# Graph attention layer with residual: the residual x is added by accumulating DMA instead of a GpSimd addition

## The diff under test

For blocks 0 to 14 the four `x_res` loads on SyncE and the single GpSimd addition go. In the place of the addition GpSimd issues four transfers of 128 x 256 floats (128 KB) that add x into `y` in SBUF while they move. ScalarE's row sums now wait for these four. The last block still loads `x_res`.

```diff
@@ sync engine @@
-                load_x(0, 0)
                 with sp.Fori(0, NAH - 1) as ah:
...
-                    sp.wait_ge(s_sq, 2 * RT * ah + RT)
-                    load_x(ah, 1)
                     store(ah, 0)
                     sp.wait_ge(s_p, 2 * GB * ah + 2 * GB)
                     load_rows(ah + 1, 1)
-                    sp.wait_ge(s_sq, 2 * RT * ah + 2 * RT)
-                    load_x(ah + 1, 0)
                     store(ah, 1)
@@ gpsimd @@
-                def residual(e):
+                def residual(ah, r_, e):
 
                     pool.wait_ge(s_g, 4 * e + 12)
-                    pool.wait_ge(s_xr, 16 * RT * e + 16 * RT)
-                    nc.gpsimd.tensor_tensor(y[:], y[:], x_res[:], ALU.add).then_inc(s_y, 1)
+                    for u in range(RT):
+                        pool.dma_start(y[:, u, :], x_t[ah // 2, ah % 2, r_, u], accum_op=ALU.add).then_inc(s_y, 16)
...
-                            residual(t - 1)
+                            residual(ah if r_ == 1 else ah - 1, 1 - r_, t - 1)
@@ scalar @@
-                        act.wait_ge(s_y, e + 1)
+                        act.wait_ge(s_y, 16 * RT * e + 16 * RT)
@@ vector, last block @@
-                dve.wait_ge(s_xr, 16 * RT * NB)
+                dve.wait_ge(s_xr, 16 * RT)
```

## The computation

```python
Wh = X @ W.T                                  # X: 8192 x 256, W: 256 x 256
s_i, s_j = Wh @ r_src, Wh @ r_dst
e = s_i[:, None] + s_j[None, :]               # 8192 x 8192
e = jnp.where(e >= 0, e, 0.2 * e)
e = jnp.where(A == 0, -jnp.inf, e)            # A: int32, 8192 x 8192, sparse
attention = jax.nn.softmax(e, axis=1)
g = jax.nn.gelu(attention @ Wh, approximate=False)
out = layernorm(x + g, axis=-1)               # eps 1e-5, no scale or bias
```

## Where the time went without the edit

| what | value |
|---|---|
| time, median of 3 (lowest to highest) | 1662.57 us (1662.44 to 1663.69) |
| span of the profiled execution | 1658.4 us |
| PE busy | 1572.9 us (95%) |
| DVE busy | 1528.0 us (92%) |
| ACT busy | 1177.3 us (71%) |
| POOL busy | 435.6 us (26%) |
| queue q0 (issued by POOL): packets, MB, share of 16 engines | 270336, 134.25, 62.3% |
| queue q1 (issued by SP): packets, MB, share of 16 engines | 26032, 29.67, 5.8% |
| chain that ended last | PE 81%, DMA 6%, issue 6%, DVE 3%, ACT 3% |
| `x_res` loads | 64 transfers of 128 KB, 2.3 us from issue to landing |

### Profiler output for the unedited kernel

The page is one execution under the profiler, slowest core; times in us unless marked ns, Lnnn a source line. Parts: engine busy times, 40 slices in busy tenths (PEclk is TensorE's granted clock), DMA queues, the critical chain, the costliest instruction groups (busy, mean ns, idle before and its releaser), DMA issues.

```text
span 1658.4 us, 37778 instructions
## 1 busy us (share of the span) xinstructions
PE 1572.9 (95%) x12685; PEld 1548.5 (93%) x12685; DVE 1528.0 (92%) x1916; ACT 1177.3 (71%) x1527; POOL 435.6 (26%) x615
## 2 busy tenths in 40 slices
PE   5869999999999999999999999999999999999996
PEld 3659999999999999999999999999999999999996
DVE  2669999999999999999999999999999999999996
ACT  2556777777776777777676776777677777767773
POOL 1002223223232321323232223232332132323221
PEclk9999999999999999999999999999999999999998
DMA  6237766877667685867677686867768686776751
GB/s 106 98 80 104 102 84 90 127 93 120 90 93 111 92 122 76 128 82 111 98 107 103 81 128 82 127 85 106 108 92 126 80 127 83 99 110 96 106 77 38
DMA packets 296416, 164.36 MB, mean 99 GB/s; under 512 B 11440, under 2 KB 290224, under 8 KB 296368
## 3 DMA queue, kind: packets, MB, share of 16 engines
q0 software_dynamic: 270336, 134.25, 62.3%
q1 hardware_dynamic: 26032, 29.67, 5.8%
HBM read 289.67 MB, written 8.42 MB: 180 GB/s over the span
## 4 chain that ended last, share of the span: by engine, by line
PE 81%; DMA 6%; issue 6%; DVE 3%; ACT 3%; POOL 0%; SPq 0%; DVEq 0%; POOLq 0%; ACTq 0%
PE acc L650 27%; PE acc L660 27%; PE acc L653 27%; DMA Pw<-in_x 6%; DVE Pw L509 3%; ACT P_hi L420 2%; PE acc L608 0%; DVE P_lo L519 0%; ACT gates L347 0%; SPq L189 0%; DMA R_row<-w_rows 0%; DMA w_rows<-w_in 0%; DVEq L509 0%; POOL adj_in L250 0%; PE acc L619 0%
## 5 line engine op out<-in xcount | busy, mean ns | idle before, releaser
L650 PE MATMUL acc<-WV_hi,P_hi 128*128 (+1 forms) x4096 | 1009.2, 284 | 37.8 <-ACT P_hi L420 37.8
L653 PE MATMUL acc<-WV_lo,P_hi 128*128 (+1 forms) x4096 | 1006.8, 283 | 0.0
L650 PEld LDWEIGHTS acc<-WV_hi,P_hi 128*128 128x128 f32 x4096 | 781.2, 191 | 42.1 <-issue 30.4
L420 ACT CAST P_hi<-Pw 128x1024 fp32r<-128x1024 f32 x512 | 536.0, 1047 | 370.4 <-DVE Pw L509 213.9
L653 PEld LDWEIGHTS acc<-WV_lo,P_hi 128*128 128x128 f32 x4096 | 779.5, 190 | 0.0
L509 DVE SCALAR_TENSOR_TENSOR Pw<-R_row,X,gatesT 128x512 f32<-128x512 f32 x1024 | 748.1, 782 | 2.5 <-DMA R_row<-w_rows 2.5
L519 DVE TENSOR_TENSOR P_lo<-Pw,P_hi 128x1024 fp32r<-128x1024 f32 x512 | 626.7, 1224 | 50.9 <-ACT P_hi L420 48.6
L660 PE MATMUL acc<-WV_hi,P_lo 128*128 (+1 forms) x4096 | 581.4, 285 | 0.8 <-DVE P_lo L519 0.8
L250 POOL DMA_DIRECT2D adj_in<-in_adj x512 | 329.2, 650 | 903.6 <-ACT gates L347 889.9
L347 ACT ACTIVATE gates<-adj_in 128x1024 uint8<-128x1024 bf16 x512 | 536.8, 1048 | 33.3 <-DMA adj_in<-in_adj 24.9
L660 PEld LDWEIGHTS acc<-WV_hi,P_lo 128*128 128x128 f32 x4096 | 533.2, 191 | 1.0 <-DVE P_lo L519 1.0
(11 more groups left out here) (58 smaller groups left out, 264.1 us busy)
## 6 DMA issues: line engine op xcount, KB each, us to landing
adj_in<-in_adj POOLq DMA_DIRECT2D x512, 256.0 KB, 5.3
Pw<-in_x SPq DMA_DIRECT2D x32, 256.0 KB
x_res<-in_x SPq DMA_DIRECT2D x64, 128.0 KB, 2.3
out<-y SPq DMA_DIRECT2D x64, 128.0 KB, 6.0
R_row<-w_rows SPq DMA_DIRECT2D x16, 256.0 KB, 6.8
w_in<-in_L_gnn_W SPq DMA_DIRECT2D x1, 256.0 KB, 2.7
w_rows<-w_in SPq DMA_DIRECT2D x1, 32.0 KB, 2.1
r_in<-in_L_gnn_r SPq DMA_DIRECT2D x1, 2.0 KB, 2.7
```

Of the source, the lines that this page charges most:

```text
L420: nc.scalar.copy(P_hi[:, u % 2], Pw[u][:]).then_inc(s_hi, 1)
L650: nc.tensor.matmul(acc[r_][:, v, 0:HC], P_hi[:, u % 2, par, bass.ts(v, P)], WV_hi[:, k, :], start=(first and u == 0 and par == 0), stop=False)
L653: nc.tensor.matmul(acc[r_][:, v, 0:FOUT], P_hi[:, u % 2, par, bass.ts(v, P)], WV_lo[:, k, :], start=False, stop=False)
```

## Timing with the edit

New time over old: 0.971, so faster.

The changed kernel takes 1614.47 us (median of four, 1613.34 to 1618.34) against 1662.74 us (1662.44 to 1663.69) for the kernel before: ratio 0.971, 95% interval 0.9696 to 0.9724, so 48 us or 2.9% faster.

The account below looks back on a forecast made before the run. Away from the block ends TensorE was taken to bound the kernel. About 2.3 us won at each residual made 35 us in all (upper bound 50 us), giving a forecast of 1628 us, range 1612 to 1650.

Parts of the forecast that it names:

- The cause: At each of 15 residuals GpSimd's addition of 2.41 us stops VectorE about 2.7 us; TensorE runs dry nearly 2 us.
- The loads: The x_res loads on SyncE lay off the path, so removing them gives nothing.
- The issues on GpSimd: Four more issues by GpSimd at each residual, about 2.6 us, cost TensorE nothing, like those of an adjacency load.
- The landing: Transfers queue behind an adjacency load landing after 5.3 us; row sums, at least 14 us after last gelu, find the sum.
- the way to a loss that it named: Transfers land over 4 us after ScalarE wants them in every block: some 60 us more than won, about 1690; slower 0.08.
- The size: Over the whole kernel 35 us can be won, predicted time 1628 us; faster by over 0.2% had chance 0.86.
- the loss for each residual: Residuals come 94.3 us apart, 768 matmuls need about 92 us, so about 2.3 us can be won at each.
- The other bound of the prediction: Upper bound from one block: 28 matmuls of 0.12 us are 3.3 us for each residual, 50 us for 15.

## Looking back

### Why the prediction was right

**The cause.** The residual's addition on GpSimd held VectorE. At 14 of the 15 residuals one of VectorE's weight instructions (those that make `Pw`), normally 0.75 us, was held for about as long as the addition lasted (2.7 us against 2.4): four of them took 5.47 us where they take 2.73 us after the change. At the first residual it was the instruction that makes `P_lo`, normally 1.23 us:

```profile
247.01 3.44 DVE L519 TENSOR_TENSOR P_lo<-Pw,P_hi 128x1024 fp32r<-128x1024 f32 x1
```

TensorE, with only small buffers ahead of it, ran dry for about 2 us at 13 of the 15 residuals, and behind 10 of these 13 its clock fell to about half for some 3 us. With the addition left out altogether and nothing in its place the kernel took 1615.7 us, with the accumulating transfers 1614.5 us, with the addition 1662.7 us. So the addition was the whole 48 us, and the transfers cost nothing that can be measured. An addition of the same size whose result nobody needs, put into the changed kernel, brought 35 us back.

**Reading and writing.** A copy of 128x768 floats on GpSimd, which reads one operand and writes one, lengthened VectorE's four weight instructions from 2.73 to between 3.31 and 3.44 us, and a fill of the same area, which only writes, left them at 2.74 us. The Trainium skill, page "SBUF — State Buffer", section "Who interferes with whom", says that a VectorE instruction with two inputs in SBUF contends with a GpSimd instruction that reads SBUF, and not with one that only writes. The runs agree: the weight instruction has two such inputs (`R_row` and the gates), and so has the one that makes `P_lo`. The same section of the Trainium skill says that the order of issue decides which of the two waits. The starts of the rows do not bear that out: the held weight instruction starts at 805.94 us and the addition, which is not held, at 806.45. The copy has two lengths, 0.82 us at eight residuals and 1.34 us at seven, so there it seems to wait at times; but a weight instruction starts 0.09 us ahead of it both at a residual where the copy takes 0.82 us and at one where it takes 1.34 us. What decides who waits stays open here.

**The loads.** The prediction held that leaving out the loads of `x_res` gives nothing. With all of them put back the changed kernel took 1614.4 us, against 1614.5 us without. Right.

**The issues on GpSimd.** It held that the four more transfers that GpSimd issues cost TensorE nothing, and took their 2.6 us from the four issues of an adjacency load. They are dearer than those (3.62 us for four, against about 2.6), but VectorE's instructions beside them are no longer than elsewhere, and TensorE did 103 matmuls in the 12 us around them, as in a quiet stretch. Right in its effect, too low in the size of the issue.

**The landing.** It held that the sum would be in `y` before ScalarE forms the row sums, by a distance of 14 us from the last gelu and a landing in 5.3 us. The distance is 14.6 us. The transfers land in 5.4 to 8.7 us (median 5.9), and in no block did ScalarE wait for them:

```profile
DMA to landing us min/median/max: 5.4/5.9/8.7
```

The last of the four was there 4.5 to 4.8 us ahead of the row sums in most blocks and 1.9 us in the tightest. So the prediction was right here, with a margin of a few us. A late landing, the way to a loss that it named, was seen once in each kernel with an unneeded instruction on GpSimd ahead of the transfers, where that instruction started some 9.5 us late at the first residual: ScalarE then waited for 2.7 to 5.6 us. With the unneeded fill, whose other blocks lost nothing, the whole kernel took 5 us longer.

**The size.** The forecast gain was 35 us and the measured one 48 us; 1614.5 us lies near the lower end of the range of 1612 to 1650. The step that missed is the loss for each residual, set at 2.3 us from the distance of the residuals in the trace, 94.3 us, less 92 us for the matmuls. It divided 1567.3 - 247.0 by 14, but the first addition started about 9.5 us late for a reason of its own, as the idle time in its group on the page before says:

```profile
L271 POOL TENSOR_TENSOR y<-y,x_res 128x1024 f32<-128x1024 f32 x15 | 36.1, 2408 | 9.6 <-issue 9.5
```

That made the mean distance too short. By ScalarE's row sums, four in each block, which do not have that flaw, the blocks lie 95.1 us apart ((1339.4 - 8.6) / 14, 8.6 us being three groups of 2.87), and 92.1 us after the change ((1298.6 - 8.6) / 14). So the loss was 2.9 us for each residual: 14 of them make the 40.8 us that the profiled executions show between first and last row sum. The other bound of the prediction, 28 matmuls missing or 3.3 us, 50 us in all, was read from a residual that TensorE's clock followed down, and came nearer to the timed 48 us.

**Profiled and timed.** The profiled executions differ by 41.8 us and the medians by 48 us. The clock goes in that direction: the profiled execution before had a mean granted clock of 0.983, others of the same kernel 0.979 to 0.985, the fastest of them (1658.8 us) 0.985 and the slowest (1666.9 us) 0.980; the changed kernel's profiled one had 0.990 and its others 0.992 to 0.993. Taking 1 minus the clock times the span as the time lost to the clock, an estimate, it is about 33 us at 0.98 before and 13 us at 0.992 after. So of 48 us some 20 would be clock and some 28 a dry TensorE, by this estimate; in the profiled pair TensorE's busy time gives 16.0 us and its idle time 25.8 us.

**What stays open.** The unneeded addition cost 35 us and not 48. In its profiled execution, 12.2 us shorter than that of the kernel before, 8.7 us are TensorE's busy time: low clock stretches follow 3 of its residuals instead of 10. The other 3.5 us are its idle time: 6 of the 15 additions strike an instruction of VectorE that nobody waits for yet, and TensorE is dry for 0.75 us instead of 1.92. That the place of the strike sets the gap is read from the timelines; it was not tested by moving the addition. Why the clock drops behind some of the 2 us gaps and not behind others was not tried either, so how much of the 48 us another kernel would see is not known. Nor was VectorE's side varied: every instruction that was seen held has two inputs in SBUF, and no experiment put one with a single input beside the addition.

### What to carry to other kernels

Where VectorE sits close behind a saturated TensorE, look in the timeline for single VectorE instructions that are several times their usual length beside a GpSimd instruction: 15 additions of 2.4 us, 2% of the span by themselves, cost 2.9% of the time, though GpSimd was busy for only 26% of it. What matters is whether the hold outlasts the slack: in this kernel 2.7 us left TensorE dry for 2 us, 1.6 us left it dry for 0.8 us at about half of the residuals, and 0.6 to 0.7 us did not reach it. Work that GpSimd does by reading SBUF can be given to a transfer that accumulates, if its landing time (here 5.4 to 8.7 us) fits before the reader. And take a loss for each block from an instruction in the steady state, never from a first occurrence, which may start late for its own reasons.

### What the runs showed of the hardware

- GpSimd held VectorE's instructions with two inputs in SBUF where it read, and not where it only wrote: VectorE's four weight instructions, 2.73 us by themselves, took 5.42 to 5.47 us beside an addition of 2.4 us (4.89 us where it struck the third of them), 4.32 us beside one of 1.3 us, 3.31 to 3.44 us beside a copy of 0.82 or 1.34 us, and 2.74 us beside a fill of 0.73 us.
- Four accumulating transfers of 128 KB need 3.62 us of GpSimd to issue, against 2.6 us for four adjacency loads of 256 KB, and no VectorE instruction beside them is longer. They land 5.9 us after their issue (median), behind an adjacency load in the same queue.
- TensorE's granted clock fell from 2.4 to 1.2 GHz behind 10 of the 13 gaps of about 2 us in the kernel before (19 matmuls in 3.40 us, against 30 in the next 3.40 us), and behind 3 of 8 gaps of 1.92 us with the unneeded addition. It fell behind none of the 15 gaps of 0.74 to 0.82 us in these kernels.
- The first elementwise instruction that GpSimd reaches among the blocks starts 9.3 to 9.6 us late, waiting for nothing that the profile shows, in each of these kernels; in the changed kernel it falls on the small multiplication that makes the mean, and costs nothing that its trace shows.
